# Bias tiles of a mixture of experts as one stacked float32r matmul, with an output ring of 5 in place of 10

**Trace summary.** How to read it: one execution, slowest core, us unless ns; L and a number is a source line. 1 busy time by engine, 2 the same in 40 slices (tenths; PEclk the granted TensorE clock), 3 DMA queues, 4 the chain that set the end, 5 groups by cost and what they waited for, 6 DMA issues and landing times.

```text
span 268.2 us, 3229 instructions
## 1 busy us (share of the span) xinstructions
PE 203.4 (76%) x896; PEld 136.4 (51%) x896; DVE 198.6 (74%) x296; ACT 141.6 (53%) x223; POOL 141.0 (53%) x125
## 2 busy tenths in 40 slices
PE   0599999996876589441999999999999999950000
PEld 0484363644665477241667767677676776720000
DVE  0654763479999996871287989979899798924993
ACT  3402566496423012100298989889898898702420
POOL 0001010706998600346876878778787573663671
PEclk9999999998896555555599999999999999985555
DMA  6999807998153489902359999999999631029932
GB/s 163 399 392 384 323 0 286 424 356 330 60 195 98 176 288 381 396 5 66 95 156 359 334 328 377 354 368 351 383 372 339 257 123 38 20 69 328 363 149 100
DMA packets 19373, 66.96 MB, mean 250 GB/s; under 512 B 3424, under 2 KB 3552, under 8 KB 14624
## 3 DMA queue, kind: packets, MB, share of 16 engines
q1 hardware_dynamic: 15064, 57.29, 58.1%
q0 software_dynamic: 4096, 8.40, 9.4%
q10 hardware_dynamic: 200, 1.12, 1.0%
HBM read 60.47 MB, written 10.52 MB: 265 GB/s over the span
## 4 chain that ended last, share of the span: by engine, by line
PE 62%; DVE 20%; DMA 7%; issue 5%; ACT 3%; SPq 1%; POOLq 0%; DVEq 0%; ACTq 0%
PE ps_m L1063 11%; PE ps_m L1061 11%; PE ps_m L1062 11%; PE ps_m L1072 7%; PE ps_t L1214 5%; PE ps_t L1119 3%; DMA raw<-y_rows 2%; PE ps_y L1228 2%; DMA raw<-in_w2t 2%; DVE h L676 2%; DVE w_lo L607 2%; DVE raw L906 2%; DVE h L674 2%; PE ps_t L1061 2%; DVE stats L615 2%
## 5 line engine op out<-in xcount | busy, mean ns | idle before, releaser
L607 DVE TENSOR_TENSOR w_lo<-raw,w_hi 128x1024 fp32r<-128x1024 f32 x56 | 70.6, 1286 | 14.2 <-ACT w_hi L417 14.2
L417 ACT CAST w_hi<-raw 128x1024 fp32r<-128x1024 f32 x56 | 57.0, 1052 | 6.8 <-DMA raw<-in_w 3.0
L1061 PE MATMUL ps_m<-w_hi,ht_hi 128*96 128x512 f32 x128 | 52.9, 413 | 0.0
L1063 PE MATMUL ps_m<-w_hi,ht_lo 128*96 128x512 f32 x128 | 51.2, 400 | 0.0
L1062 PE MATMUL ps_m<-w_lo,ht_hi 128*96 128x512 f32 x128 | 51.1, 399 | 0.0
L854 DVE TENSOR_TENSOR ht_lo<-ps_t,ht_hi 128x384 fp32r<-128x384 f32 x32 | 17.7, 552 | 12.2 <-ACT ht_hi L556 6.7
L939 POOL TENSOR_SCALAR rstd<-mv 128x1 f32<-128x1 f32 (+1 forms) x10 | 5.1, 508 | 41.0 <-DVE mv L616 41.0
L1063 PEld LDWEIGHTS ps_m<-w_hi,ht_lo 128*96 128x96 f32 x128 | 21.1, 165 | 9.1 <-issue 0.6
L1062 PEld LDWEIGHTS ps_m<-w_lo,ht_hi 128*96 128x96 f32 x128 | 21.2, 166 | 6.8 <-issue 0.5
L1061 PEld LDWEIGHTS ps_m<-w_hi,ht_hi 128*96 128x96 f32 x128 | 21.2, 165 | 7.0
L1072 PE MATMUL ps_m<-raw,c_silu 128*4 128x512 f32 x48 | 21.4, 592 | 0.1
(11 more groups left out here) (143 smaller groups left out, 410.5 us busy)
## 6 DMA issues: line engine op xcount, KB each, us to landing
raw<-in_wexp SPq DMA_DIRECT2D x26, 1024.0 KB, 10.1
raw<-in_wmod SPq DMA_DIRECT2D x6, 1024.0 KB, 13.8
bc<-in_wexp SPq DMA_DIRECT2D x6, 1024.0 KB, 10.3
raw<-y_rows SPq DMA_DIRECT2D x8, 512.0 KB, 7.8
bc<-mod_rows SPq DMA_DIRECT2D x3, 1024.0 KB, 7.2
xs<-in_x SPq DMA_DIRECT2D x2, 1024.0 KB, 12.8
h_rows<-h SPq DMA_DIRECT2D x8, 256.0 KB, 2.1
out<-xs SPq DMA_DIRECT2D x8, 256.0 KB, 2.5
```

The costliest lines, as they stand in the source:

```text
L417: s.copy(w_hi[:, u % 2, c, :], slot3(slot)[:, c, :]).then_inc(hi_ready, 1)
L607: d.tensor_tensor(w_lo[:, j % 2, c, :], slot3(slot)[:, c, :], w_hi[:, j % 2, c, :].bitcast(F32), ALU.subtract).then_inc(lo_ready, 1)
L1061: t_.matmul(out_, l_hi(c), r_hi(c), start=(c == 0), stop=False)
L1063: ins = t_.matmul(out_, l_lo(c), r_hi(c), start=False, stop=(c == NC - 1))
```

**Old kernel.**

| | before |
|---|---|
| median of 3 runs | 269.69 us |
| profiled execution, span | 268.2 us |
| TensorE matmul busy | 203.4 us (76%) |
| VectorE busy | 198.6 us (74%) |
| ScalarE busy | 141.6 us (53%) |
| GpSimd busy | 141.0 us (53%) |
| VectorE L867, scaling of a bias tile, 140 to 236 us | x6, 683 ns each |
| ScalarE L542, copy of 32x128 shares, 140 to 236 us | x5, 289 ns each; x2, 292 ns each |
| GpSimd L971, sum of the shares, 128x256 | 1.05 us, at 110.18 us |

**Computes.**

```python
x = x + ga * _L0_attn_ref(h, w1, w2, b2, sparse_mask)
h = _layernorm(x) * (1 + cb) + sb
...
logits = xf @ gate_w.T
w, idx = jax.lax.top_k(logits, 2)
w = softmax(w)
combine = zeros((T, 32)).at[arange(T)[:, None], idx].add(w)
def body(acc, params):
    W, b, c = params
    return (acc + c[:, None] * (xf @ W.T + b), None)
out, _ = scan(body, zeros_like(xf), (expert_w, expert_b, combine.T))
...
x = x + gb * out
```

**Modification.** The shares are written three times side by side, so that their transposed form stands on 96 partitions. The expert biases are loaded three times onto 96 partitions. Partitions 0 to 31 and 32 to 63 of the stacked biases hold the rounded part, partitions 64 to 95 the rest; of the picked shares, partitions 32 to 63 hold the rest and the others the rounded part. One float32r matmul over 96 partitions then sums the three split products. VectorE subtracts once for the biases and once for each tile. The output ring has 5 buffers (four of `g`, one of `h2`); `act` and `y_more` are no longer part of it, and `y_more` is gone.

```diff
-Y_RING = 10
+Y_RING = 5
...
-        y_more = sb("y_more", [P, 3, D])
+        share_now = sb("share_now", [3 * E, PAIR, P], F32R)
+        b_stack = sb("b_stack", [3 * E, D], F32R)
...
-        ring_y = [g[0:S, n, :] for n in range(4)] + [act[0:S, t, :] for t in range(PAIR)] + [
-            h2[0:S, 1, :]] + [y_more[0:S, n, :] for n in range(3)]
+        ring_y = [g[0:S, n, :] for n in range(4)] + [h2[0:S, 1, :]]
...
-        share_t = bc[0:E, 0, 0:2, :].rearrange("p a d -> p (a d)")
-        b_exp = bc[0:E, 0, 2, :]
-        share_now = bc[0:E, 0, 3, 0:PAIR * P].rearrange("p (a m) -> p a m", a=PAIR)
+
+        share_3 = g[:, 0:2, :].rearrange("p a d -> p (a d)")[:, 0:NT * 3 * E].rearrange(
+            "p (n j e) -> p n j e", n=NT, j=3)
+        share_t = bc[0:3 * E, 0, 0:2, :].rearrange("p a d -> p (a d)")
+        b_exp = bc[0:3 * E, 0, 2, :]
...
-            a.dma_start(b_exp, bexp).then_inc(bexp_landed, 16)
+            for j in range(3):
+                a.dma_start(b_exp[j * E:(j + 1) * E, :], bexp).then_inc(bexp_landed, 16)
...
-                s.copy(share_t[:, h * 512:(h + 1) * 512], ps_t[0:E, 2 + h, :]).then_inc(share_t_read, 1)
+                s.copy(share_t[:, h * 512:(h + 1) * 512], ps_t[0:3 * E, 2 + h, :]).then_inc(share_t_read, 1)
+            a.wait_ge(bexp_landed, 3 * 16)
+            s.copy(b_stack[:], b_exp).then_inc(b_hi_done, 1)
...
+            v.wait_ge(b_hi_done, 1)
+            d.tensor_tensor(b_stack[2 * E:, :], b_exp[2 * E:, :], b_stack[2 * E:, :].bitcast(F32), ALU.subtract
+                            ).then_inc(b_lo_done, 1)
             rows_lo(0, 0)
...
+            def share_lo(i, j):
+
+                v.wait_ge(share_picked, i * PAIR + j + 1)
+                d.tensor_tensor(share_now[E:2 * E, j, :], share_t[E:2 * E, bass.ds(i * (PAIR * P) + j * P, P)],
+                                share_now[E:2 * E, j, :].bitcast(F32), ALU.subtract).then_inc(share_lo_done, 1)
+
...
                     step(i, u)
+                    if u in SHARE_STEPS:
+                        share_lo(i, SHARE_STEPS.index(u))
                     if u - 2 in SHARE_STEPS:
                         bias(i, SHARE_STEPS.index(u - 2))
+            for j in range(PAIR):
+                share_lo(TURNS, j)
...
-            q7.tensor_tensor(share, share, share_tmp, ALU.add).then_inc(share_ready, 1)
+            q7.tensor_tensor(share_3, share.unsqueeze(2).broadcast_to([P, NT, 3, E]),
+                             share_tmp.unsqueeze(2).broadcast_to([P, NT, 3, E]), ALU.add).then_inc(share_ready, 1)
...
-                ins = t_.transpose(ps_t[0:E, 2 + n // 4, (n % 4) * P:(n % 4 + 1) * P], share[:, n, :], ident)
+                ins = t_.transpose(ps_t[0:3 * E, 2 + n // 4, (n % 4) * P:(n % 4 + 1) * P],
+                                   share_3[:, n, :, :].rearrange("p j e -> p (j e)"), ident)
...
-            pe.wait_ge(bexp_landed, 16)
+            pe.wait_ge(b_lo_done, 1)
...
-                pe.wait_ge(share_picked, i * PAIR + j + 1)
+                pe.wait_ge(share_lo_done, i * PAIR + j + 1)
                 pe.wait_ge(bias_scaled, i * PAIR + j + 1)
-                t_.matmul(ps_y[:, j, :], share_now[:, j, :], b_exp,
+                t_.matmul(ps_y[:, j, :], share_now[:, j, :], b_stack[:],
                           start=True, stop=True).then_inc(bias_done, 1)
```

More of the change, by code:

```diff
@@ L196, in adaln_moe @@
         bexp_landed = sem("bexp_landed")
+        b_hi_done = sem("b_hi_done")
+        b_lo_done = sem("b_lo_done")
+        share_lo_done = sem("share_lo_done")
         silu_done = sem("silu_done")
```

**Predicted.** VectorE, at about 91.5 us against TensorE's 90.2 us, was to bound the expert loop; with hand-over idling it falls from 96 to about 93 us, near 3 us less, giving 266.9 us (range 264.8 to 268.9 us).

**Effect.** Slower: a run takes 1.4% more time than it did.

The changed kernel takes 273.73 us (median of 4, 272.77 to 274.76) against 269.74 us before (median of 4, 269.43 to 269.85): a ratio of 1.0145, 95% interval 1.0118 to 1.0173. The prediction was 266.9 us. The profiled execution after took 273.99 us, with a span of 272.2 us (268.2 us before).

A forecast was written before the change was run, and what follows sets the result against it.

The forecast's parts named there:

- the price on TensorE: Expert loop: matmul 1.05 to 0.24 us, transposes 0.48 to 0.33 us; 0.96 us less per tile, 5.8 us over six.
- The step that failed: Expert loop: VectorE at about 91.5 us, against TensorE's 90.2 us, becomes the limit.
- hand-overs: Expert loop: some idle time left between engines brings the loop to about 93 us, near 3 us less.
- VectorE's sum: Between 140 and 236 us: splits 56.4 + 14.3 + 15.5 us plus scaling 4.1 us, 90.3 of 96 us busy.
- VectorE's own work: Expert loop: six more subtractions of 32x128 elements, estimated at 0.2 us each, bring VectorE to about 91.5 us.
- The work ahead of the loop: Before the experts: tripled GpSimd add, split of expert biases and three loads fall into idle time or cost a few tenths.
- The ring of 5: Expert outputs: copies wait for a scatter issued some 15.5 us before; it lands in 8.4 us, 11.8 at most, which fits.
- the strongest way to a slower kernel: Expert loop: late scatters hold ScalarE a few tenths of a microsecond in most experts, about 271 us; chance of slower 0.10.

**Why the prediction was wrong.**

**What it got right: the price on TensorE.** The prediction took 0.96 us off each bias tile for TensorE: a float32r matmul of 0.24 us in place of a float32 one of 1.05 us, and shorter transposes behind it. Where nothing else held the loop (the subtraction of the shares one expert earlier, and a GpSimd addition of only 16 columns) four of five tiles came 15.71 to 15.72 us apart in place of 16.70 us, 0.99 us less, and the matmul took 0.23 us in the chain of waits.

**The step that failed: VectorE was counted by its sum of work, not by where the new work stands.** The prediction saw VectorE nearly full, added 0.2 us for each new subtraction, let the loop run at the larger of the two engines' sums, and gave about 1.5 us in 93 us to hand-overs. That misses what the new hand-over costs. For a bias tile TensorE used to need only a copy of the shares that ScalarE makes behind its rounding of the weights. Now it also needs the rest of the shares from VectorE, and VectorE reaches this subtraction only behind the whole split of the weights of the expert that TensorE takes up next, which TensorE itself needs only behind the bias tile, half by half. TensorE stood still for 0.47 to 0.86 us ahead of each bias matmul in the loop (4.3 us in six tiles). This is the main cause of the loss: with the pick and the subtraction one expert earlier, and all else as changed, the kernel took 269.17 us in place of 273.73 us, and TensorE waited no longer ahead of any bias matmul. VectorE, which had been busy for 16.58 us of 17.60 us from one tile to the next, was then busy for 16.37 us of 16.47 us.

Nor was VectorE's sum the limit that the prediction made of it. Its 90.3 us of 96 us add up the durations of instructions that overlap one another in the trace; VectorE was busy for 85.70 us of those 96 us. With the subtraction one expert earlier it was busy for 15.09 us of the one stretch of 15.73 us in which its splits ran as before, and TensorE for all of it.

**VectorE's own work grew by more than the subtraction.** The forecast rested on 0.2 us more of VectorE's time per tile. The subtraction itself measured 0.28 us, but from tile to tile VectorE's busy time went from 15.22 to 16.58 us. The rest is mostly a stall beside GpSimd's addition of the bias tile: two weight splits took 2.98 to 2.99 us there before, and 3.97 to 3.98 us in three of five stretches after, where such a pair takes 2.35 us alone. Those three are the stretches of 17.6 us; the others took 16.6 us. With a GpSimd addition of 16 columns, and the subtraction one expert earlier, the pair took 2.39 us. The pair and the addition beside it, before:

```profile
181.47 2.04 POOL L998 TENSOR_TENSOR xs<-xs,h 128x512 f32<-128x512 f32 x1
182.75 2.99 DVE L607 TENSOR_TENSOR w_lo<-raw,w_hi 128x1024 fp32r<-128x1024 f32 x2
```

And after:

```profile
184.90 3.98 DVE L615 TENSOR_TENSOR w_lo<-raw,w_hi 128x1024 fp32r<-128x1024 f32 x2
185.36 1.29 POOL L1020 TENSOR_TENSOR xs<-xs,h 128x512 f32<-128x512 f32 x1
```

So the loss in the loop took two things. In the changed kernel the tiles with the wait but not the longer stall came 16.60 to 16.62 us apart; with the subtraction one expert earlier, those with the longer stall but not the wait came 16.46 to 16.47 us apart. Both are under the 16.70 us of before. With the two together the tiles came 17.6 us apart, and the wait itself grew there from 0.62 to 0.86 us. No run took the longer stall out of the changed kernel while the wait stayed.

The Trainium skill ("SBUF — State Buffer", section "Who interferes with whom") says that a VectorE instruction with two inputs in SBUF and a GpSimd instruction that reads SBUF exclude each other, and that the order of issue decides which of them is blocked. The traces agree that the two hold each other up: before, the addition took 2.04 us and the pair beside it 2.99 us; after, 1.29 us and 3.98 us. Alone, the addition took 1.28 us (behind the last expert, in the kernel before), and such a pair 2.35 us. On the order they agree only before, where the addition of 2.04 us had begun 0.32 us behind a split. After, the addition began 0.46 us behind the first split of the pair, ran through in 1.29 us, and it was the split that took longer. The 1.63 us that the pair then lost is also more than the addition's 1.29 us, so the rule is not the whole of it. This stall, and not the bare sum of work, is what kept the kernel with the subtraction one expert earlier at 16.46 us in three of its stretches instead of 15.71 us: a ring of 10 in that kernel left the 16.46 us as they were, and the short addition took them away.

**The work ahead of the loop was mis-sized.** The prediction held that the tripled add on GpSimd, the split of the expert biases and three loads fall into idle time or cost a few tenths of a microsecond. GpSimd's add of 768 in place of 256 elements took 2.14 us in place of 1.05 us, and a cast on VectorE, on the path, waited until it ended (0.94 us in place of 0.17 us); the split of the expert biases on VectorE made the first gather beside it 0.39 us longer. With both moved off the path the kernel took 272.76 us, 0.97 us less than the changed kernel, though with overlapping intervals. Together with the subtraction one expert earlier this gave 267.87 us, beside 270.34 us for the kernel before on the same chip: a ratio of 0.9914 (0.9884 to 0.9944) against 0.997 (0.9947 to 0.9992) for the earlier subtraction alone. So it cost between 1 and 1.5 us, beside the cost of the wait.

**The ring of 5: right at this kernel's pace only.** The prediction held that a scatter lands in time, and named the ring as the strongest way to a slower kernel, with 271 us. The kernel was slower, but not by that way: the ring alone in the kernel before gave 269.95 us (ratio 1.0007), and the changed kernel with a ring of 10 lost as much in its loop as with 5 (86.02 us from first to sixth tile in both), at a ratio of 1.0119 (1.0082 to 1.0156) beside the 1.0145 (1.0118 to 1.0173) of the change. Only with the subtraction one expert earlier did the ring of 5 cost: a ratio of 0.997 with 5 buffers and 0.988 with 10. The profiles of the two show 1.05 us of that in the loop. But with the work ahead of the loop moved as well, the kernel with 5 buffers took 80.82 us from first to sixth tile, against 80.86 us with 10 buffers, so where that cost arises stays open in part.

**What stays open.** In the two profiled executions 0.72 us of the 4.0 us between their spans stand already at 78 us, where the two kernels are alike; no run explains them, and the starts of that stretch differ by up to 2.0 us between the profiles of kernels whose code is alike up to 100 us (GpSimd's first product of the shares begins between 108.31 and 110.28 us).

**What to carry to other kernels.**

When a step on a bound engine gets cheaper by a new product of another engine, look in that engine's program order for what stands ahead of the new work: six subtractions of 0.28 us, each behind a whole expert's split, held TensorE for 4.3 us here, and that wait went to nothing (and the kernel's time down by 4.56 us) once they were queued one expert earlier. Take each engine's busy time in the window, and not the sum of its instructions' durations, to see how much can be won, but let the order of hand-overs say whether it is; and try a shorter ring of buffers at the pace that the kernel is meant to reach, as its cost may show only there. On engines that are off the path, an operation that grows may still hold up a neighbour that is on it.

**What the runs showed of the hardware that was not expected.**

- A VectorE cast of 128x16 elements, 0.17 us alone, took 0.94 us and ended with a GpSimd add of 128x768 elements that had begun 1.22 us earlier.
- Two weight splits on VectorE beside one GpSimd addition of 128x512 elements took 2.98 us in some tiles and 3.98 us in others; the addition took 2.04 us in a case of the first kind and 1.29 us in one of the second. In the changed kernel the tiles were 16.6 us apart in the first case and 17.6 us in the second; with the subtraction one expert earlier, 15.7 and 16.5 us.
- A gather issued by GpSimd took 1.63 us in place of 1.24 us beside a VectorE subtraction of 32x512 elements, and 1.24 us again when that subtraction was moved.
